# Three elementwise operations of the routing in the first stage go from VectorE to POOL

## The edit

POOL makes the differences `lg - top` (VectorE's `from_top` before), the product with the mask, and the product with the reciprocal of the sum. The first two stand in POOL's pass after the scale and shift of sequence k - 2, the third after the scale of sequence k - 1 and before the two large adds of sequence k. VectorE keeps the largest 8, the strike, the mask, the sum and the reciprocal, and gets two waits on POOL.

```diff
@@ def pool: after the four operations of rstd3 / nmu
+            m = k - 3
+            if 0 <= m < self.N:
...
+                pool.wait_ge(s["pick"], 5 * m + 1)
+                g.tensor_tensor(ex, lg, bcast_last(b["top"][:, :, 0], E0), ALU.subtract).then_inc(s["d_sb"], 1)
+                pool.wait_ge(s["pick"], 5 * m + 2)
+                pool.wait_ge(s["ex_sb"], m + 1)
+                pool.wait_ge(s["mask_sb"], m + 1)
+                g.tensor_tensor(by_half(ex), by_half(ex), mask, ALU.mult).then_inc(s["pick"], 1)
             n = k - 1
             if 0 <= n < self.N:
...
                 g.tensor_tensor(b["rstd"][:, :], b["rstd"][:, :], b["mhalf"][:, :], ALU.pow).then_inc(s["rstd"], 1)
+            if 0 <= m < self.N:
+                pool.wait_ge(s["pick"], 5 * m + 5)
+                if m >= 2:
+                    pool.wait_ge(self.xw_stored[m % 2], 32 * (m // 2))
+                g.tensor_tensor(b[f"xw{m % 2}"][:, :, D:ROW], ex, bcast_last(b["esum"][:, :], E0), ALU.mult).then_inc(s["w_sb"], 1)
             n = k
@@ def dve
             def pick_top():
                 dve.wait_ge(s["lg_sb"], m + 1)
+                if m:
+                    dve.wait_ge(s["d_sb"], m)
...
-            def from_top():
-                v.tensor_tensor(ex, lg, bcast_last(b["top"][:, :, 0], E0), ALU.subtract).then_inc(s["d_sb"], 1)
...
                 dve.wait_ge(s["pick"], 5 * m + 1)
-                if m < self.N - 1:
-                    from_top()
                 strike()
...
-                if m == self.N - 1:
-                    from_top()
...
-            if 0 <= m < self.N:
-                dve.wait_ge(s["ex_sb"], m + 1)
-                dve.wait_ge(s["mask_sb"], m + 1)
-                v.tensor_tensor(by_half(ex), by_half(ex), mask, ALU.mult).then_inc(s["pick"], 1)
...
                 dve.wait_ge(s["pick"], 5 * m + 3)
+                if m:
+                    dve.wait_ge(s["w_sb"], m)
                 v.tensor_reduce(b["esum"][:, :], ex, AX.X, ALU.add).then_inc(s["pick"], 1)
...
-                dve.wait_ge(s["pick"], 5 * m + 5)
-                if m >= 2:
-                    dve.wait_ge(self.xw_stored[m % 2], 32 * (m // 2))
-                v.tensor_tensor(b[f"xw{m % 2}"][:, :, D:ROW], ex, bcast_last(b["esum"][:, :], E0), ALU.mult).then_inc(s["w_sb"], 1)
```

More of the change, by code:

```diff
@@ L240, in pool, with by_half @@
                 g.tensor_tensor(b["nmu"][:, :], b["nmu"][:, :], b["rstd3"][:, :], ALU.mult).then_inc(s["rstd3_step"], 1)
+            m = k - 3
+            if 0 <= m < self.N:
+                ex = b[f"ex{m % 2}"][:, :].rearrange("p (j e) -> p j e", e=E0)
+                mask = b["mask"][:, m // 4, :, :, m % 4, :]
+                def by_half(ap):
+                    return ap.rearrange("p j (h e) -> p j h e", h=2)
+                lg = b[f"lg{m % 2}"][:, :].rearrange("p (j e) -> p j e", e=E0)
+                pool.wait_ge(s["pick"], 5 * m + 1)
[4 more added lines that the diff above has]
+                g.tensor_tensor(by_half(ex), by_half(ex), mask, ALU.mult).then_inc(s["pick"], 1)
             n = k - 1
```

## The computation

```python
x = _layernorm(x + _L0_attn_ref(x, ...))       # first layer
logits = x @ router_w.T                         # T x 64
probs = softmax(logits)
topk_w, topk_ids = top_k(probs, 8)
topk_w = topk_w / sum(topk_w)                   # weights of the 8 chosen, summing to 1
```

## Baseline

| | |
|---|---|
| median of 3 runs | 653.39 us (651.93, 657.60, 653.39) |
| the profiled execution's own time | 650.66 us |
| its span in the profile | 648.6 us |
| VectorE (DVE) busy | 463.5 us, 71% of the span |
| POOL busy | 434.0 us, 67% |
| ScalarE (ACT) busy | 304.6 us, 47% |
| TensorE (PE) busy | 559.6 us, 86% |

### Profiler output for the unedited kernel

How to read it: one execution, slowest core, us unless ns; L and a number is a source line. 1 busy time by engine, 2 the same in 40 slices (tenths; PEclk the granted TensorE clock), 3 DMA queues, 4 the chain that set the end, 5 groups by cost and what they waited for, 6 DMA issues and landing times.

```text
span 648.6 us, 10359 instructions
## 1 busy us (share of the span) xinstructions
PE 559.6 (86%) x3195; PEld 455.6 (70%) x3195; DVE 463.5 (71%) x1566; ACT 304.6 (47%) x825; POOL 434.0 (67%) x478
## 2 busy tenths in 40 slices
PE   4978888699257977999899999999999999999993
PEld 3767777555146755777687887878878788788772
DVE  1468788879959432486677879878787787886873
ACT  2566766439302121225464736637356364463440
POOL 5554354318575666537887988979979799753673
PEclk9999998989655555589999999999999999999997
DMA  5697756649420112152230030300303000000000
GB/s 130 162 309 273 287 199 234 268 116 244 100 79 30 50 52 61 39 196 89 110 131 1 10 138 8 139 1 9 139 10 108 30 10 10 1 18 1 9 9 16
DMA packets 47224, 62.03 MB, mean 96 GB/s; under 512 B 13026, under 2 KB 39873, under 8 KB 46146
## 3 DMA queue, kind: packets, MB, share of 16 engines
q1 hardware_dynamic: 44610, 56.15, 27.2%
q0 software_dynamic: 2560, 5.23, 2.8%
HBM read 35.16 MB, written 24.13 MB: 91 GB/s over the span
## 4 chain that ended last, share of the span: by engine, by line
PE 51%; DVE 19%; issue 5%; POOL 4%; another core or an unknown queue 2%; ACT 2%; DMA 1%; POOLq 0%; DVEq 0%
PE pair L1421 8%; PE pair L1423 8%; PE pair L1422 8%; PE pair L1754 4%; DVE c_g L1222 2%; PE pair L1533 2%; PE pair L1764 2%; PE pair L1469 2%; PE pair L1543 2%; DVE cand L1950 2%; POOL c_acc L934 2%; PE pair L2060 2%; DVE keyT L1952 2%; PE pair L1538 2%
## 5 line engine op out<-in xcount | busy, mean ns | idle before, releaser
L934 POOL TENSOR_TENSOR c_acc<-c_acc,c_g 128x512 f32<-128x512 f32 x112 | 144.6, 1291 | 37.6 <-DVE c_g L1222 30.3
L1070 ACT ACTIVATE c_sg<-pair 128x256 f32<-128x256 f32 x256 | 95.3, 385 | 93.3 <-PE pair L1423 90.7
L1222 DVE SCALAR_TENSOR_TENSOR c_g<-pair,c_comb,c_sg 128x256 f32<-128x256 f32 x224 | 100.3, 477 | 27.4 <-ACT c_sg L1070 23.6
L1421 PE MATMUL pair<-c_w_hi,c_x3h 128*128 128x512 f32 x256 | 109.0, 426 | 12.1 <-DVE c_g L1222 11.2
L1423 PE MATMUL pair<-c_w_hi,c_x3l 128*128 128x512 f32 x256 | 101.0, 395 | 0.0
L1422 PE MATMUL pair<-c_w_lo,c_x3h 128*128 128x512 f32 x256 | 100.7, 393 | 0.0
L1421 PEld LDWEIGHTS pair<-c_w_hi,c_x3h 128*128 128x128 f32 x256 | 48.2, 188 | 23.4 <-DVE c_g L1222 14.1
L1423 PEld LDWEIGHTS pair<-c_w_hi,c_x3l 128*128 128x128 f32 x256 | 48.1, 188 | 11.3
L1422 PEld LDWEIGHTS pair<-c_w_lo,c_x3h 128*128 128x128 f32 x256 | 48.3, 189 | 8.1
L1832 POOL DMA_INDIRECT routed_rows<-x1T_all,dest_row x32 | 31.7, 992 | 25.4 <-DVE x1T_all L1744 14.7
L1827 POOL DMA_INDIRECT rows_all<-token_rows,tok_row x32 | 31.3, 978 | 14.8 <-issue 9.1
(11 more groups left out here) (373 smaller groups left out, 1491.0 us busy)
## 6 DMA issues: line engine op xcount, KB each, us to landing
routed_rows<-rows_all SPq DMA_DIRECT2D x8, 2048.0 KB
c_c<-routed_rows SPq DMA_DIRECT2D x7, 2048.0 KB, 8.0
token_rows<-a_xw SPq DMA_DIRECT2D x8, 384.0 KB, 2.8
a_x<-in_L_attn_x SPq DMA_DIRECT2D x8, 256.0 KB, 3.4
base_all<-a_xw SPq DMA_DIRECT2D x8, 256.0 KB, 3.4
c_c<-routed_rows SPq DMA_DIRECT2D x4, 512.0 KB, 4.7
out<-c_outb SPq DMA_DIRECT2D x16, 128.0 KB, 1.8
wgu_late<-in_L_ffn_w_gate SPq DMA_DIRECT2D x4, 480.0 KB, 7.8
```

Source lines behind the costliest of these rows:

```text
L934: g.tensor_tensor(acc, acc, b["g"][:, (2 * uf + i) % 4, :, :], ALU.add).then_inc(s["acc"], 1)
L1070: a_.activation(b[f"sg{q % 2}"][:, x, :], self.pair[q % 2][:, x, H1:2 * H1], SIG).then_inc(s["sig"], 1)
L1222: v.scalar_tensor_tensor(out=dst, in0=self.pair[q % 2][:, x, 0:H1], scalar=b[f"comb{uf}"][:, j * E1 + e:j * E1 + e + 1], in1=b[f"sg{q % 2} ...
L1421: t.matmul(dst, w_hi, x_hi, start=start, stop=False)
```

## Measured

The kernel now needs 1.4% more time.

| | before | changed |
|---|---|---|
| median | 653.44 us (10 runs) | 661.52 us (10 runs, 658.96 to 667.27) |
| ratio to before | | 1.0137, 95% interval 1.010 to 1.0174 |
| the profiled execution's own time | 650.66 us | 661.69 us |
| its span | 648.6 us | 659.9 us |
| VectorE busy | 463.5 us | 459.1 us |

The kernel is slower by 8.1 us by the medians, about 9 us by the ratio. VectorE's busy time fell by 4.4 us and POOL's rose by 15.2 us. In the profiled executions the first stage's end, the start of the first long maximum on `cand`, moved from 139.0 to 148.8 us, 9.8 of the 11.3 us by which the span grew.

What follows compares the result with a forecast made beforehand. The prediction took a first-stage cycle of waits among VectorE, POOL and ScalarE, 13.1 us per sequence, as the bound; seven sequences at +0.95 to +1.1 us gave about +7, of which 6.6 was taken: 660.0 us, range 656.0 to 664.0.

Steps and rivals of the forecast that it cites:

- the ring of engines: First stage: waits among VectorE, POOL and ScalarE set the pass, 13.1 us per sequence; moved work lands on it.
- The delay by the differences: ScalarE's normalisation, behind POOL's differences (about 0.55 us) and the exponential (about 0.35): starts 0.95 us later per sequence.
- The saving on VectorE: Only the last product leaves VectorE's critical stretch: 0.34 us less per sequence; differences and mask product lay in waiting time.
- The longer overlap with POOL: VectorE's first four adds: a third POOL product ahead lengthens their overlap with POOL's large adds, perhaps 0.5 us.
- The sum for the ring: First stage: +0.95 - 0.34 + 0.5 = +1.1 us per steady sequence; about +7 us in all, 6.6 taken.
- The terms for the seven passes: First stage: three steady sequences at +1.1 us, two with key work at +0.95, two in the drain at +1.0.
- The other side: 651.5 us if the adds' excess is not POOL's and differences precede the scale's chain; only 0.34 us per sequence counts.

Runs made afterwards that it cites:

- the second trace: The changed kernel run once more without any edit, to get another trace: 663.83 us, ratio to before 1.0137 (1.0085 to 1.0189), steady pass 14.18 us.

## Looking back

### Why the prediction held, and where it was off

The prediction was 660.0 us with a range of 656 to 664; 661.5 us was measured (before: 653.4).

**The main cause was named and is shown.** The prediction said that the operations taken from VectorE lie mostly in time for which it waits anyway, and that the differences, once on POOL, land on the ring of engines that sets the length of a pass (VectorE's adds and aggregate, POOL's scale and shift, ScalarE's normalisation and squares, VectorE's next gain product): POOL makes them only after the scale and shift, ScalarE's exponential needs them, and the normalisation stands behind the exponential. In the changed kernel the normalisation started 0.93 us after the shift was ready, in the kernel before 0.08 us. With the differences alone put back on VectorE the kernel took 653.45 us, a ratio to before of 1.0018 (0.9978 to 1.0058), where the changed kernel has 1.0137 (1.010 to 1.0174); with the differences alone moved, the pass grew by 0.81 of the 1.10 us. About half of the pass's growth is a matter of order alone: with the three operations still on POOL, but the differences made ahead of the scale, the pass fell from 14.16 to 13.59 us and the kernel to 656.03 us, a ratio of 1.0086 (1.0046 to 1.0126). Of the 0.53 us over before that are left there, 0.33 are the two products' (13.39 us with the differences on VectorE) and 0.20 the later start of the scale. The Trainium skill, PSUM — Partial Sum Buffer, section "Engine vs sequencer instructions", states that the queues of ScalarE, VectorE and GpSimdE are strict FIFO. By that rule, the trace agrees: ScalarE sat idle for 1.54 us at the exponential, with the normalisation's scale and shift ready for the last 0.6 us of it.

**The delay by the differences was priced too high: 0.95 us was predicted, 0.77 measured.** The two durations that the prediction gave for it, 0.55 us for the differences and 0.35 for the exponential, add up to 0.90 and not to 0.95; they measured 0.62 and 0.32. From the end of VectorE's aggregate to the normalisation it went from 1.91 to 2.68 us. Behind the shift it is 0.85 us more; ahead of it about 0.1 less, since the first of POOL's four operations takes 0.20 us where it took 0.29 beside VectorE's differences (0.29 again with them back on VectorE).

**The saving on VectorE was a little more: 0.34 us per pass was predicted, 0.49 measured.** With the last product gone, the way from the gain product to the first add went from 2.89 to 2.40 us, since the gap behind the reciprocal went as well.

**The longer overlap with POOL was mis-sized: 0.5 us was predicted, 0.85 measured.** The prediction held that a third POOL product just ahead of POOL's two large operations makes VectorE's adds run beside them for longer. VectorE's first four adds went from 2.15 to 3.00 us. The cause was right: with the last product put back on VectorE they took 2.16 us, with POOL's second large add cut to one column 1.92 us. The size was a guess, where the kernel of before had it in its trace: in its pass from 41.88 us, where both large operations lie beside the adds, they took 3.00 us, and in its last pass, with none beside them, 1.14. Each large operation stretches one add of 0.34 us to about its own length: of the four, one took 1.38 us before, and two were long after (the longest 1.42). For POOL's first large operation, with the last product ahead of it and VectorE's adds 0.49 us sooner, now starts 0.15 us behind the first add (88.89 and 88.74 us), where it had started 0.9 us ahead of it (82.98 and 83.89) and was nearly done. With the saving, the last product costs 0.32 us per pass net (14.16 us against 13.84 with it put back), where the prediction's -0.34 and +0.5 gave 0.16. The mask product costs nothing: the pass is 13.87 us with the differences alone on POOL and 13.84 with the mask product there too. The Trainium skill, SBUF — State Buffer, section "Who interferes with whom", says that VectorE and GpSimd share one port pair as an exclusive lock, and that a VectorE instruction with two SBUF inputs contends with a GpSimd instruction that reads SBUF. By that rule, the trace agrees: both inputs of these adds lie in SBUF, and one add for each large operation of POOL lasts about as long as that operation.

**The sum for the ring held, as its errors offset, which is luck.** The overlap was priced 0.35 us too low, the delay 0.18 too high and the saving 0.15 too low. The terms for the seven passes add up to 7.2 us, of which 6.6 was taken. Measured, six passes gave +0.80, +1.12, +1.11, +1.05, +0.99 and +0.79 us (each from the trace of the changed kernel in which TensorE's clock was higher in that pass; the last two have some half-clock time in both kernels), and the way from the last gain product to the last normalisation +1.4, 7.3 us in all. The first stage, from the gain product near 27 us to the first long maximum on `cand`, took 9.7 us more in both traces of the changed kernel.

**TensorE's clock had no term, and over 2 us of the stage's 9.7 go with it.** Of the 2.4 us beyond the 7.3 in the first trace, 2.3 are two passes in which TensorE ran partly at 1.2 GHz: the one from 41.92 us took 15.69 us where the second trace has 13.81, the next 14.57 where full clock gives 14.16. In the second trace that first stretch was at full clock, and passes from 69, 83 and 99 us were longer by 0.4, 1.5 and 1.4 us instead, of which a shorter end of the stage (1.2 us less from the last normalisation on) gave part back. The trace of before has its passes from 55 to 94 us within 0.06 us of each other, all at full clock, and so has the trace with the differences back on VectorE from 54 to 94 us. The stretch at 41 to 49 us cannot come from the change, which had not acted by then. Whether the later ones come more often because the pass is longer was not settled: there are two traces of the changed kernel and one of each other, and the kernel with POOL's second large add cut short, whose pass at full clock is 13.37 us, had two passes of 15.7 and 15.8 us with such stretches. The clock is not the main cause: single executions on one chip at the same mean granted clock took 654.65 us before and 660.20 changed at 0.896, and 655.57 and 664.34 at 0.894.

**The other side did not come.** The prediction's way to a faster kernel asked for adds whose length has nothing to do with POOL, and for differences made before POOL's scale was needed. The first is refuted by the adds' 1.92 us with POOL's second large add cut to one column. The second did not happen in the changed kernel; with the differences moved ahead of the scale the kernel was still slower than before, with a ratio of 1.0086, as the differences then held up the scale by 0.3 us.

### What to carry to other kernels

Before moving an operation to a less busy engine, look at who waits for its result and what stands behind that consumer in its own queue. Here differences that VectorE had made while it waited anyway came to stand, with 0.6 us on POOL and 0.3 us of exponential, between POOL's shift and ScalarE's normalisation, and 4.4 us less busy time on VectorE went with 8 us more of time. If such an operation has to move, see whether it can stand ahead of the other chain on the new engine: that order alone gave back half of the pass's growth (0.57 of 1.10 us). And each long POOL operation beside these VectorE adds of two SBUF operands added 0.8 to 1.0 us to them, so count POOL's long operations in VectorE's critical stretch. Passes of the old kernel with another number of them beside the adds (3.00, 2.15 and 1.14 us for two, one and none) show the price ahead of any run.

### What the runs showed of the hardware

- A VectorE add of 128x128 f32 from two SBUF operands takes 0.34 us alone and 1.13 to 1.42 us beside a POOL operation of 1.09 to 1.27 us; POOL's own are little longer for it (1.04 to 1.09 us for the first).
- POOL takes 0.61 us for 128x256 f32 with one operand broadcast and 0.72 us with two full ones, against 0.40 to 0.43 us on VectorE before.
- TensorE's granted clock fell to 0.57 of full over 41 to 49 us in one trace and stayed at 1.00 in another of the same program, with the same instructions ahead of it (8.10 and 8.09 us busy of the 11 before). Passes with a stretch near half clock took 0.4 to 1.9 us longer, though TensorE's work is only a part of what such a pass waits for.
